# Two pieces of the context's sums per chunk, and sixteen tangents of the first chunk made by GpSimd in wide instructions ahead of those sums

## The chip, the cores and the metric

The kernel runs on one core of a Trainium2 chip. The metric is the device time of one execution in microseconds (us). The engines are named as the profile names them: PE (TensorE matmul), PEld (its weight loads), DVE (VectorE), ACT (ScalarE), POOL (GpSimd), SP (SyncE, which here only issues DMAs). ACTq and POOLq are the sequencers of those engines when they issue a DMA.

## What is computed

Two graph layers over N = 4096 nodes with 128 features. The adjacency matrix `adj` is 4096 x 4096 in float32.

```python
h = maximum(layernorm(x), 0)
# layer 0, hyperbolic: x_tangent is made of h, weight and bias, row by row
h = proj(mobius_add(proj(mobius_matvec(weight, h)), hyp_bias))
x_tangent = logmap0(h)
support_t = adj @ x_tangent
x = x + proj(expmap0(relu(logmap0(proj(expmap0(support_t))))))
h = maximum(layernorm(x), 0)
# layer 1, attention over the edges of adj; its logits need only context
in_fts = context @ W_common.T
left, right = in_fts @ w_left + b_left, in_fts @ w_right + b_right
logits = leaky_relu(left[:, None] + right[None, :], 0.2), -inf where adj <= 0
x = x + relu(softmax(logits) @ h)
```

## The kernel before

There are two phases. **Phase 1** computes `adj @ x_tangent` in eight chunks c of 512 rows. A chunk has 32 units k: DVE turns a block of the adjacency matrix (`turn_block`, L999), PE multiplies it with two blocks of tangents in four matmuls (L716). There are four slots for turned units, so DVE can be at most four units ahead of PE. ACT reads every two turned units (a half, 16 of them in a chunk) and writes the signs of their entries into the mask of the edges (L871); DVE turns unit k only after ACT has signed the half that was in its slot. **Phase 2** is the attention (L749, 2048 matmuls), which starts when phase 1 is over.

Between the halves and units of chunk c stand the steps that finish chunk p = c - 1, at fixed places of each engine's queue. PE transposes the result behind unit 2 (`turn_support`, four matmuls of L703). ACT copies it at half 0 and squares it at half 4; DVE reduces the squares behind units 12 and 13 (L1139, which sets `sums_ready`). POOL then runs `shrink(p)` (L558 to L562; L561 sets `shrunk_ready`). ACT takes a tanh behind half 9 (L839), for which it waits for `shrunk_ready`. POOL runs `residual(p)` (L569 to L573, which sets `x1_ready`) and stores the rows (L589). DVE takes the statistics of those rows behind units 28 to 30 (L1145, L1152), for which it waits for `x1_ready`. POOL runs `affine(p)` (L579 to L582), and ACT normalizes behind half 2 of the chunk after (L848), for which it waits for `affine`. POOL's `load_x` (L596) brings the rows of x for the next chunk.

POOL has a second task: the two sums of the context with 256 weights, for 4096 nodes (`beside`). They are cut into 16 pieces, by turns a product (L492, one instruction on 128 x 2048) and a sum (L501, eight instructions from 128 x 1024 down to 128 x 8). Four small pieces follow: `sums_and_rows`, `store_rows`, `widen_largest`, `exponents`. Pieces 0 to 7 run ahead of `shrink(0)`, then three run in each chunk. The results are first needed where phase 2 starts; two maxima are taken of them on DVE and PE at fixed units, and one exponential on ACT.

The tangents: x_tangent of a block of 128 nodes is `mx * scale + hb * shift`, with one scale and one shift per node. Before, ACT makes `hb * shift` in PSUM (L813, `bias_part`) and DVE the rest (L1117, `tangent`), block by block in the order in which the units of chunk 0 need them: two at each of units 0 to 3, 8 to 11, 16 to 19 and 24 to 27. The sixteen at units 16 to 19 and 24 to 27 are the last two runs of eight.

Every engine takes its queue in order: what stands behind a wait does not run before the wait is over.

Of the kernel before, what the change touches and what calls it, by code (L numbers as in the profile page):

```python
# [40 lines left out]
ALU = mybir.AluOpType  # L41
# [4 lines left out]
P = 128  # L46
Q = 32
NQ = P // Q
L = 4
# [7 lines left out]
XT_AHEAD = 4  # L57
BESIDE = 8
BESIDE_FIRST = 8
HIGH_BY_ACT = 5  # L60
CLIPPED_BY_POOL = 2
LOW, HIGH = range(NQ // 2), range(NQ // 2, NQ)
# [24 lines left out]
def bass_two_graph_layers(nc, x, adj, weight, bias, context, w_common, w_left, b_left, w_right, b_right, out):  # L87
# [3 lines left out]
    NC = N // CH  # L91
    TH = NC * HALVES
    GW = 2 * D + 2
    assert D == P and NC % 2 == 0 and NC >= 4 and w_common.shape == (P, C)

    with ExitStack() as ctx:
# [3 lines left out]
        def sem(name):  # L100
            return ctx.enter_context(nc.semaphore(name))
# [156 lines left out]
        roots_asked, roots_done = sem("roots_asked"), sem("roots_done")  # L258
        act_asked, act_done = sem("act_asked"), sem("act_done")
        tangent_scales, fb_ready, xt_ready = sem("tangent_scales"), sem("fb_ready"), sem("xt_ready")  # L260
        v_made, v_copied = sem("v_made"), sem("v_copied")
        beside_step, nl_stored, factors_ready = sem("beside_step"), sem("nl_stored"), sem("factors_ready")
        r_ready, top_ready = sem("r_ready"), sem("top_ready")
# [177 lines left out]
        def _(pool):  # L441
# [89 lines left out]
            def scaled_weights():  # L531
                pool.wait_ge(exponentials_done, 1)
                two = factors[:, 2:4, :].rearrange("p a k -> p (a k)")
                tt(two, two, constants[:, 1:2].broadcast_to([P, 2 * NK]), ALU.mult).then_inc(factors_ready, 1)

            part_order = [last_part] + list(range(last_part))
            turns = [(w, part) for part in part_order for w in range(2)]

# [47 lines left out]
            def store_x1(p):  # L586
                pool.wait_ge(x1_ready, p + 1)
                for b in range(NQ):
                    pool.dma_start(out_n[p, b], xk[b * Q:(b + 1) * Q]).then_inc(x1_stored, 16)  # L589
# [10 lines left out]
            for l in range(L):  # L600
                pool.wait_ge(cx_in[l], 16 * NQ)
            pool.wait_ge(tangent_scales, 1)
            for n in range(BESIDE_FIRST):
                beside(n)
            for p in range(NC - 1):
                shrink(p)
                beside(BESIDE_FIRST + 3 * p + 0)
                if p == NC - 2:
                    scaled_weights()
                residual(p)  # L610
                store_x1(p)
                beside(BESIDE_FIRST + 3 * p + 1)
                affine(p)
                beside(BESIDE_FIRST + 3 * p + 2)
                load_x(p + 1)

            pool.wait_ge(weight_cols, 1)
# [40 lines left out]
        def _(pe):  # L658
# [47 lines left out]
            def product(c, parity):  # L706
                number = isinstance(c, int)
                if not number or c >= 2:
                    pe.wait_ge(support_copied, c - 1)
                for k in range(NK):  # L710
                    pe.wait_ge(block_turned, c * NK + k + 1)
                    if number and c == 0:
                        pe.wait_ge(xt_ready, tangent_order.index(blocks_of(c, k)[1]) + 1)
                    l, h = run_and_half(c, k // L)
                    for j in range(2):
                        mm = pe.matmul(acc[parity][:, h], xt[:, tangent_order.index(blocks_of(c, k)[j]), :],  # L716
                                       turned[:, k % TSLOTS, j * (CH // 2):(j + 1) * (CH // 2)],
                                       start=(l == 0 and k % L == 0 and j == 0),
                                       stop=(l == L - 1 and k % L == L - 1 and j == 1))
                    mm.then_inc(block_multiplied, 1)  # L720
                    if k == 2 and not (number and c == 0):
                        turn_support(c - 1)
                    if k == 0 and c == NC // 2 + 1:
                        pe.wait_ge(top_widened, 1)
                        pe.matmul(ps_top, top_wide, ident[:], start=True, stop=True).then_inc(top_spread, 1)
            for c_ in range(NC):
# [33 lines left out]
        def _(act):  # L760
# [94 lines left out]
            def signs(c, parity):  # L855
                number = isinstance(c, int)
                acc_of[0] = acc[1 - parity]
                steps = {}
                if c >= 1:
                    copy, squares, tanh, _ = post_steps(c - 1)  # L860
                    steps = {0: copy, 4: squares, 9: tanh}
                if c >= 2:
                    steps[2] = post_steps(c - 2)[3]
                if c == NC - 2:
                    steps[7] = exponentials
                mc = mask[:, c].rearrange("p (s l) (h i) -> p l h s i", l=L, h=2)
                for half in range(TH):
                    act.wait_ge(block_turned, c * NK + HB * (half + 1))
                    slots = half % HALVES * HB
                    (l, h), s = run_and_half(c, half // HALVES), half % HALVES * L  # L870
                    nc.scalar.activation(mc[:, l, h, s:s + L],  # L871
                                         turned[:, slots:slots + HB, :].rearrange("p s (j i) -> p (s j) i", j=2),
                                         ACT.Sign, bias=constants[:, 4:5], scale=EDGE_SCALE).then_inc(
                        half_signed, 1)
                    if number and c == 0:
                        for n in range(XT_AHEAD + half * HB, min(NK, XT_AHEAD + (half + 1) * HB)):
                            bias_part(n)
                    if half in steps:
                        steps[half]()
                    if half % HALVES == HALVES - 1:  # L880
                        tile = behind[c * NC + half // HALVES]
                        if tile is not None:
                            load_tile(act, tile // NC, tile % NC, HIGH)
# [63 lines left out]
        def _(dve):  # L947
# [210 lines left out]
            def turn(c, parity):  # L1158
                number = isinstance(c, int)
                steps = {} if number and c == 0 else post_steps(c - 1)  # L1160
                for k in range(NK):
                    if not (number and c == 0 and k < TSLOTS):
                        turn_block(c, k)
                    if number and c == 0 and k // L % 2 == 0:
                        for k_ in blocks_of(c, k):
                            tangent(tangent_order.index(k_))
                    if k in steps:
                        steps[k]()
                    if c == NC // 2 and k == 15:
                        dve.wait_ge(r_ready, 1)  # L1170
                        v.reduce_max(extreme[:, 0:1], r_col[:], AX_X).then_inc(top_ready, 1)
                        dve.wait_ge(neg_ready, 1)
                        v.transpose(neg_rows, neg_l).then_inc(neg_turned, 1)
                    if c == NC // 2 + 1 and k == 3:
                        dve.wait_ge(top_spread, 1)
                        v.reduce_max(extreme[:, 1:2], ps_top, AX_X).then_inc(top_ready, 1)
            for c in range(NC):
# [145 lines left out]
```

## Time and profile before

| | |
|---|---|
| median of 3 runs | 556.22 us (555.71 to 556.75) |
| the profiled execution | 554.63 us, of which its span is 552.8 us |
| PE busy | 480.3 us (87%) |
| DVE busy | 447.1 us (81%) |
| ACT busy | 314.0 us (57%) |
| POOL busy | 271.7 us (49%) |
| phase 1 on PE (L716) | 50.7 to 291.9 us |
| phase 2 on PE (L749) | from 300.3 us |

PE is busy nearly all the time of both phases, so what counts is where it starts, where it waits in between, and how fast its clock runs. The share of POOL is an average: it is nearly full from 57 to 186 us and has little to do later in phase 1.

### The profile page before, as it was taken

What the parts mean: (1) busy time and instruction counts of PE and PEld (TensorE: products, weight loads), DVE (VectorE), ACT (ScalarE), POOL (GpSimd) and SP (SyncE); (2) the same over time, 40 slices, a digit from 0 to 9 for tenths busy, and PEclk for the clock granted to TensorE, in tenths of its full rate; (3) what the DMA queues carried; (4) which work ended last, traced back from release to release, by engine and by line L of the source; (5) the groups of instructions that cost most, each with busy time, mean ns of one, the idle gap of its engine ahead of it and who ended that gap; (6) DMA issues with size and microseconds to landing.
All of it is one profiled execution on the core that took longest, in us unless ns stands there. A gap on an engine that the chain in (4) does not pass through costs nothing.

```text
span 552.8 us, 9390 instructions
## 1 busy us (share of the span) xinstructions
PE 480.3 (87%) x3209; PEld 413.2 (75%) x3209; DVE 447.1 (81%) x907; ACT 314.0 (57%) x466; POOL 271.7 (49%) x348
## 2 busy tenths in 40 slices
PE   1733879999999999999994777899999999999995
PEld 1622758877787788888883556788888888888884
DVE  3997878777787798888888899968788787878763
ACT  1584767748586778686866632535353535353521
POOL 6840899999999675535357996202020202020200
PEclk9985999999999999999997879999999999999998
DMA  7899999999999999998970000110101010101010
GB/s 171 186 234 223 252 300 301 275 280 266 311 289 320 260 332 320 338 293 218 273 194 20 22 18 28 32 40 20 39 18 41 13 46 8 52 2 38 1 39 20
DMA packets 91851, 84.75 MB, mean 153 GB/s; under 512 B 7552, under 2 KB 89728, under 8 KB 91808
## 3 DMA queue, kind: packets, MB, share of 16 engines
q1 hardware_dynamic: 56032, 48.64, 35.4%
q10 hardware_dynamic: 33424, 31.20, 20.5%
q0 software_dynamic: 2352, 4.35, 2.9%
q8 instruction: 25, 0.41, 0.3%
q14 instruction: 18, 0.15, 0.1%
HBM read 79.96 MB, written 4.21 MB: 152 GB/s over the span
## 4 chain that ended last, share of the span: by engine, by line
PE 54%; POOL 24%; DVE 7%; SPq 7%; issue 3%; DMA 3%; ACT 2%; ACTq 0%; POOLq 0%; DVEq 0%
PE ps L749 35%; PE ps L716 19%; POOL mask L501 8%; POOL mask L492 7%; SPq L382 3%; SPq L299 2%; DVE room L1234 2%; DMA mask<-in_L_gnn_context_dram 2%; DVE room L1201 2%; SPq L373 2%; DVE room L1185 1%; POOL out_dram L589 1%; POOL post L559 1%; POOL xk L596 1%; DVE room L1208 1%
## 5 line engine op out<-in xcount | busy, mean ns | idle before, releaser
L716 PE MATMUL ps<-room 128*128 128x256 f32 x1024 | 227.9, 382 | 28.5 <-DVE room L1117 22.7
L749 PE MATMUL ps<-room 128*128 128x258 f16 x2048 | 232.3, 276 | 20.5 <-POOL room L629 15.0
L749 PEld LDWEIGHTS ps<-room 128*128 128x128 fp8e4 x2048 | 200.5, 98 | 52.3 <-issue 16.0
L716 PEld LDWEIGHTS ps<-room 128*128 128x128 f32 x1024 | 193.4, 191 | 60.6 <-DVE room L999 27.5
L871 ACT ACTIVATE mask<-room,constants 128x1024 int8<-128x1024 f32 x128 | 146.1, 1145 | 59.0 <-DVE room L999 56.3
L999 DVE STREAM_TRANSPOSE room<-room 128x512 f32<-128x512 f32 x184 | 124.5, 697 | 19.8 <-PE ps L716 11.2
L643 POOL TENSOR_TENSOR h_room<-h_room 128x512 f32<-128x512 f32 x7 | 8.9, 1275 | 146.3 <-DVE post L1275 146.3
L1201 DVE SCALAR_TENSOR_TENSOR room<-mask,constants,room 128x512 int32<-128x512 int32 x64 | 64.5, 1007 | 10.8 <-ACT room L919 10.8
L919 ACT ACTIVATE room<-relu_u,r_col 128x512 int8<-128x512 f32 x64 | 42.0, 713 | 40.6 <-PE ps L749 40.6
L919 ACT ACTIVATE room<-room,r_col 128x512 int8<-128x512 f32 x62 | 40.9, 712 | 34.5 <-PE ps L749 34.5
L999 DVE STREAM_TRANSPOSE room<-mask 128x512 f32<-128x512 f32 x72 | 48.9, 697 | 8.6 <-PE ps L716 4.2
L1208 DVE SCALAR_TENSOR_TENSOR room<-mask,constants,room 128x512 int32<-128x512 int32 x64 | 48.3, 754 | 0.3
L492 POOL TENSOR_TENSOR mask<-mask,h_room 128x2048 f32<-128x2048 f32 x8 | 36.4, 4544 | 22.9 <-DMA mask<-in_L_gnn_context_dram 22.5
L501 POOL TENSOR_TENSOR mask<-mask 128x1024 f32<-128x1024 f32 (+6 forms) x56 | 45.0, 804 | 4.2
L1185 DVE TENSOR_SCALAR room<-room,r_col 128x512 int8<-128x512 f32 x66 | 36.6, 598 | 9.3 <-PE ps L749 9.3
L940 ACT ACTIVATE h_room<-ps,factors 128x258 f32<-128x258 f32 x32 | 15.2, 477 | 48.7 <-PE ps L749 47.7
L1185 DVE TENSOR_SCALAR room<-relu_u,r_col 128x512 int8<-128x512 f32 x64 | 32.1, 542 | 9.9 <-PE ps L749 9.9
L1264 DVE SCALAR_TENSOR_TENSOR h_room<-ps,factors,h_room 128x258 f32<-128x258 f32 x32 | 15.2, 484 | 16.8 <-ACT h_room L940 16.1
L596 POOL DMA_DIRECT2D xk<-in_x_dram x32 | 18.1, 571 | 20.5 <-ACT h_room L848 19.9
L848 ACT ACTIVATE h_room<-xk,post 128x128 f32<-128x128 f32 x32 | 13.1, 481 | 16.0 <-POOL post L582 16.0
L589 POOL DMA_DIRECT2D out_dram<-xk x32 | 18.3, 582 | 2.4 <-POOL xk L573 2.4
L1234 DVE SCALAR_TENSOR_TENSOR room<-h_room,factors,room 128x128 f16<-128x128 f32 x32 | 16.7, 581 | 0.0
(160 smaller groups left out, 343.1 us busy)
## 6 DMA issues: line engine op xcount, KB each, us to landing
room<-in_adj_dram SPq DMA_DIRECT2D x100, 256.0 KB, 7.6
room<-in_adj_dram ACTq DMA_DIRECT2D x84, 256.0 KB, 8.3
mask<-in_adj_dram SPq DMA_DIRECT2D x40, 256.0 KB, 8.1
mask<-in_adj_dram ACTq DMA_DIRECT2D x32, 256.0 KB, 9.0
mask<-in_L_gnn_context_dram SPq DMA_DIRECT2D x16, 256.0 KB, 11.7
xk<-in_x_dram POOLq DMA_DIRECT2D x32, 64.0 KB, 6.4
out_dram<-xk POOLq DMA_DIRECT2D x32, 64.0 KB, 4.8
h_room<-out_dram SPq DMA_DIRECT2D x32, 64.0 KB, 2.4
```

Of the source, the lines that this page charges most:

```text
L492: side(tt(room_of, cx[:, ks, :], v_rows[:, w, :].unsqueeze(1).broadcast_to([P, BESIDE, C]), ALU.mult))
L501: side(tt(dst, room_of[:, :, 0:n], room_of[:, :, n:2 * n], ALU.add))
L589: pool.dma_start(out_n[p, b], xk[b * Q:(b + 1) * Q]).then_inc(x1_stored, 16)
L716: mm = pe.matmul(acc[parity][:, h], xt[:, tangent_order.index(blocks_of(c, k)[j]), :], turned[:, k % TSLOTS, j * (CH // 2):(j + 1) * (CH / ...
L749: mm = pe.matmul(ps[:, 2 * t + w, 0:GW], part[slot(c, g)][:, kk, t * P:(t + 1) * P], G[w][:, k, :], start=(k == 0), stop=(k == NK - 1))
L871: nc.scalar.activation(mc[:, l, h, s:s + L], turned[:, slots:slots + HB, :].rearrange("p s (j i) -> p (s j) i", j=2), ACT.Sign, bias=const ...
L919: ins = nc.scalar.activation(signs_of[slot(c, g)][:, kk, :], nl[parity], ACT.Sign, scale=-1.0, bias=r_col[:, k:k + 1])
L999: v.transpose(turned[:, k % TSLOTS, :].rearrange("p (j r i) -> p j r i", j=2, r=RH), loaded[slot_of[c * NC + g]][:, :, 2 * l * Q:2 * (l + ...
L1185: ins = v.tensor_scalar(signs_of[slot(c, g)][:, kk, :], nl[parity], r_col[:, k:k + 1], -1.0, ALU.is_gt, ALU.mult)
L1201: v.scalar_tensor_tensor(out=neg_words[n], in0=edges_of(c, g), scalar=ones, in1=neg_words[n], op0=ALU.bitwise_and, op1=ALU.bitwise_and).th ...
L1208: v.scalar_tensor_tensor(out=pos_words[n], in0=edges_of(c, g), scalar=ones, in1=neg_words[n], op0=ALU.bitwise_and, op1=ALU.bitwise_xor).th ...
L1234: v.scalar_tensor_tensor(out=G[1][:, k, D:2 * D], in0=h2[:, k, :], scalar=s1_col[:, k:k + 1], in1=G[1][:, k, 0:D], op0=ALU.mult, op1=ALU.s ...
```

## The change

GpSimd makes the last sixteen tangents of the first chunk, as two runs of eight blocks. A run is three instructions on 128 x 1024: `mx * scale`, `hb * shift` into a part of `x_in` that is free by then, and their sum. Both runs stand in POOL's queue behind the same waits as the first piece of the context's sums and ahead of that piece. DVE and ACT make only the first sixteen (`POOL_FROM` = 16); PE waits for `xt_by_pool` instead of `xt_ready` at the units of the last two runs.

In POOL's loop over the chunks, two pieces run in each instead of three, and `residual` and `store_x1` follow `shrink` directly; before, a piece stood between `shrink` and `residual`. Pieces 8 to 19 then take six chunks instead of four, and the two maxima, their spreading on PE and the exponential are moved later to match: DVE's from chunk 4, unit 15 and chunk 5, unit 3 to chunk 6, unit 6 and chunk 7, unit 6; PE's (L725) from chunk 5, unit 0 to chunk 7, unit 3; ACT's from chunk 6, half 7 to chunk 7, half 10.

```diff
+RUNS_BY_POOL = 2
+    POOL_FROM = (L - RUNS_BY_POOL) * NK // L
...
+            wide_bias = x_in[:, NK // 2:NK // 2 + NK // L, :]
+
+            def tangents(run):
...
+                n = run * NK // L
+                ks, rows = slice(run, NK, L), xt[:, n:n + NK // L, :]
...
+                done = run - (L - RUNS_BY_POOL)
+                if done:
+                    pool.wait_ge(xt_by_pool, done)
+                scale, shift = (sv[:, m, ks].unsqueeze(2).broadcast_to([P, NK // L, D]) for m in (13, 14))
+                tt(rows, mx[:, ks, 0:D], scale, ALU.mult).then_inc(scaled_by_pool, 1)
+                tt(wide_bias, hb.unsqueeze(1).broadcast_to([P, NK // L, D]), shift, ALU.mult).then_inc(scaled_by_pool, 1)
+                pool.wait_ge(scaled_by_pool, 2 * done + 2)
+                tt(rows, rows, wide_bias, ALU.add).then_inc(xt_by_pool, 1)
...
             pool.wait_ge(tangent_scales, 1)
+            for run in range(L - RUNS_BY_POOL, L):
+                tangents(run)
             for n in range(BESIDE_FIRST):
                 beside(n)
             for p in range(NC - 1):
                 shrink(p)
-                beside(BESIDE_FIRST + 3 * p + 0)
+                residual(p)
+                store_x1(p)
+                beside(BESIDE_FIRST + 2 * p + 0)
                 if p == NC - 2:
                     scaled_weights()
-                residual(p)
-                store_x1(p)
-                beside(BESIDE_FIRST + 3 * p + 1)
                 affine(p)
-                beside(BESIDE_FIRST + 3 * p + 2)
+                beside(BESIDE_FIRST + 2 * p + 1)
                 load_x(p + 1)
...
-                        for n in range(XT_AHEAD + half * HB, min(NK, XT_AHEAD + (half + 1) * HB)):
+                        for n in range(XT_AHEAD + half * HB, min(POOL_FROM, XT_AHEAD + (half + 1) * HB)):
                             bias_part(n)
...
-                            tangent(tangent_order.index(k_))
+                            if tangent_order.index(k_) < POOL_FROM:
+                                tangent(tangent_order.index(k_))
```

**POOL, where the context has landed.** Before, the first piece (`L492`) follows the loads of x for chunk 0.

```order
L483 COPY mask<-h2_room 128x256 [waits context_weights_in]
L596 DMA xk<-in_x_dram 32x4x128 x4
L492 TENSOR_TENSOR mask<-mask,h2_room 128x2048 [waits context_loaded_2,context_loaded_3,context_loaded_1,tangent_scales,context_loaded_0,v_copied]
L501 TENSOR_TENSOR mask<-mask 128x8x128 [waits beside_step]
```

Now (L550, L551 and L553 are the three instructions of a run, L495 is the product of the context):

```order
L486 COPY mask<-h2_room 128x256 [waits context_weights_in]
L615 DMA xk<-in_x_dram 32x4x128 x4
L550 TENSOR_TENSOR room<-mask 128x1024 [waits context_loaded_2,context_loaded_3,context_loaded_1,tangent_scales,context_loaded_0,v_copied]
L551 TENSOR_TENSOR mask<-mask 128x1024
L553 TENSOR_TENSOR room<-room,mask 128x1024 [waits scaled_by_pool]
L550 TENSOR_TENSOR room<-mask 128x1024 [waits xt_by_pool]
```

Six wide instructions stand ahead of the eight pieces that come before `shrink(0)`.

**POOL, the steps for chunk 0, which run during chunk 1.** Before, a product stands between `shrink` and `residual`, and a sum behind the store.

```order
L561 TENSOR_TENSOR post<-post 128x4 [waits post_step]
L562 TENSOR_TENSOR post<-post,powers 128x4
L492 TENSOR_TENSOR mask<-mask,h_room 128x2048 [waits post_step]
L569 TENSOR_SCALAR post<-post 128x4 [waits tanh_ready,beside_step]
L570 TENSOR_TENSOR post<-post 128x4 [waits post_step]
L571 TENSOR_TENSOR relu_u<-relu_u,post 128x512 [waits post_step]
L573 TENSOR_TENSOR xk<-relu_u,xk 128x512 [waits xk_loaded,post_step]
L589 DMA out_dram<-xk 32x4x128 [waits x1_ready]
L589 DMA out_dram<-xk 32x4x128 x3
L501 TENSOR_TENSOR mask<-mask 128x8x128
```

Now:

```order
L580 TENSOR_TENSOR post<-post 128x4 [waits post_step]
L581 TENSOR_TENSOR post<-post,powers 128x4
L588 TENSOR_SCALAR post<-post 128x4 [waits tanh_ready,post_step]
L589 TENSOR_TENSOR post<-post 128x4 [waits post_step]
L590 TENSOR_TENSOR relu_u<-relu_u,post 128x512 [waits post_step]
L592 TENSOR_TENSOR xk<-relu_u,xk 128x512 [waits xk_loaded,post_step]
L608 DMA out_dram<-xk 32x4x128 [waits x1_ready]
L608 DMA out_dram<-xk 32x4x128 x3
L495 TENSOR_TENSOR mask<-mask,h_room 128x2048
```

The product has moved behind the store, so `x1_ready` no longer waits for it.

**ACT, halves 8 to 11 of chunk 1.** The place of the tanh is the same before and now; only the line numbers differ. Now:

```order
L895 ACTIVATE mask<-room,constants 128x4x256 [waits block_turned] x2
L863 ACT_TABLE_LOAD
L863 ACTIVATE post<-post 128x4 [waits shrunk_ready]
L302 DMA room<-in_adj_dram 32x8x256 x2
L895 ACTIVATE mask<-room,constants 128x4x256 [waits block_turned] x2
```

The signs of half 10 and of all later halves stand behind the wait for `shrunk_ready`, which POOL sets in `shrink(0)`.

## Rows read from the trace of the kernel before

**Rows 1.** The page, chain that ended last, its shares by engine:

```profile
PE 54%; POOL 24%; DVE 7%; SPq 7%; issue 3%; DMA 3%; ACT 2%; ACTq 0%; POOLq 0%; DVEq 0%
```

**Rows 2.** Timeline of PE: start us, us, what, count, [idle before, releaser]:

```profile
50.73 11.46 PE L716 MATMUL ps<-room 128*128 128x256 f32 x44 [17.26 <-DVE room L1117]
63.82 6.28 PE L716 MATMUL ps<-room 128*128 128x256 f32 x28 [1.63 <-DVE room L1117]
...
89.42 0.60 PE L703 MATMUL ps<-ident,room 128*128 128x128 f32 x4
...
119.35 0.60 PE L703 MATMUL ps<-ident,room 128*128 128x128 f32 x4
...
210.07 0.60 PE L703 MATMUL ps<-ident,room 128*128 128x128 f32 x4
...
238.14 0.60 PE L703 MATMUL ps<-ident,room 128*128 128x128 f32 x4
```

**Rows 3.** Waits, 44 to 88 us: who waited for whom, us, times, longest:

```profile
PE ps L716 <- DVE room L1117: 22.7, 6, 17.3
```

**Rows 4.** Waits, whole span:

```profile
ACT h_room L848 <- POOL post L582: 16.0, 4, 9.4
DVE stats L1145 <- POOL xk L573: 7.6, 3, 2.6
```

**Rows 5.** Timeline of POOL, first piece and `shrink(0)`:

```profile
57.02 4.54 POOL L492 TENSOR_TENSOR mask<-mask,h_room 128x2048 f32<-128x2048 f32 x1 [22.46 <-DMA mask<-in_L_gnn_context_dram]
61.63 6.08 POOL L501 TENSOR_TENSOR mask<-mask 128x1024 f32<-128x1024 f32 x7
...
101.25 0.24 POOL L558 TENSOR_SCALAR post<-post 128x8 f32<-128x8 f32 x1
...
103.69 0.20 POOL L561 TENSOR_TENSOR post<-post 128x4 f32<-128x4 f32 x1
```

**Rows 6.** Groups of POOL by shape: count | busy us, mean ns of one | idle before:

```profile
L492 POOL TENSOR_TENSOR mask<-mask,h_room 128x2048 f32<-128x2048 f32 x8 | 36.4, 4544 | 22.9 <-DMA mask<-in_L_gnn_context_dram 22.5
L501 POOL TENSOR_TENSOR mask<-mask 128x1024 f32<-128x1024 f32 x8 | 18.9, 2368 | 0.4
...
L648 POOL TENSOR_TENSOR h_room<-h_room 128x512 f32<-128x512 f32 x7 | 9.9, 1408 | 8.1 <-ACT h_room L933 8.1
...
L571 POOL TENSOR_TENSOR relu_u<-relu_u,post 128x512 f32<-128x512 f32 x8 | 8.3, 1041 | 0.6
```

**Rows 7.** Timeline of ACT, halves 9 and 10 of chunk 1:

```profile
104.48 0.20 ACT L839 ACTIVATE post<-post 128x4 f32<-128x4 f32 x1
105.40 1.15 ACT L871 ACTIVATE mask<-room,constants 128x1024 int8<-128x1024 f32 x1 [0.71 <-issue]
```

**Rows 8.** Timeline of DVE, unit 24 of chunk 1 and two more:

```profile
106.68 1.90 DVE L999 STREAM_TRANSPOSE room<-room 128x512 f32<-128x512 f32 x3 [1.24 <-ACT mask L871]
```

**Rows 9.** Busy us by stretch: PE, PEld, DVE, ACT, POOL, PEclk, DMA share, GB/s:

```profile
50.00:53.80 3.80, 3.07 (x7) 2.52 (x8) 1.83 (x8) 3.80 (x9) 0.00 (x0) 0.50 1.13 225
```

**Rows 10.** Timeline of POOL in chunk 6, where no piece runs:

```profile
241.51 2.24 POOL L596 DMA_DIRECT2D xk<-in_x_dram  x4 [6.62 <-ACT h_room L848]
246.58 0.25 POOL L558 TENSOR_SCALAR post<-post 128x8 f32<-128x8 f32 x1 [2.84 <-DVE post L1139]
...
249.16 1.04 POOL L562 TENSOR_TENSOR post<-post,powers 128x4 f32<-128x4 f32 x1
252.15 0.23 POOL L569 TENSOR_SCALAR post<-post 128x4 f32<-128x4 f32 x1 [1.94 <-ACT post L839]
...
255.43 2.29 POOL L589 DMA_DIRECT2D out_dram<-xk  x4 [0.30 <-POOL xk L573]
261.04 0.22 POOL L579 TENSOR_SCALAR post<-mv 128x4 f32<-128x4 f32 x1 [3.32 <-DVE mv L1152]
...
262.77 0.19 POOL L582 TENSOR_TENSOR post<-post 128x4 f32<-128x4 f32 x1
```

**Rows 11.** Groups of DVE: count | busy us, mean ns of one | idle before:

```profile
L1117 DVE SCALAR_TENSOR_TENSOR room<-mask,ps 128x128 f32<-128x128 f32 x32 | 9.8, 341 | 7.5 <-ACT ps L813 7.5
```

More of the change, by code:

```diff
@@ L260, in bass_two_graph_layers @@
         tangent_scales, fb_ready, xt_ready = sem("tangent_scales"), sem("fb_ready"), sem("xt_ready")
+        scaled_by_pool, xt_by_pool = sem("scaled_by_pool"), sem("xt_by_pool")
         v_made, v_copied = sem("v_made"), sem("v_copied")
@@ L534, in scaled_weights @@
                 tt(two, two, constants[:, 1:2].broadcast_to([P, 2 * NK]), ALU.mult).then_inc(factors_ready, 1)
+            wide_bias = x_in[:, NK // 2:NK // 2 + NK // L, :]
+            def tangents(run):
+                n = run * NK // L
+                ks, rows = slice(run, NK, L), xt[:, n:n + NK // L, :]
+                assert tangent_order[n:n + NK // L] == list(range(NK))[ks]
+                done = run - (L - RUNS_BY_POOL)
[6 more added lines that the diff above has]
+                tt(rows, rows, wide_bias, ALU.add).then_inc(xt_by_pool, 1)
             part_order = [last_part] + list(range(last_part))
@@ L712, in product @@
                     if number and c == 0:
-                        pe.wait_ge(xt_ready, tangent_order.index(blocks_of(c, k)[1]) + 1)
+                        n = tangent_order.index(blocks_of(c, k)[1])
+                        if n < POOL_FROM:
+                            pe.wait_ge(xt_ready, n + 1)
+                        else:
+                            pe.wait_ge(xt_by_pool, (n - POOL_FROM) // (NK // L) + 1)
                     l, h = run_and_half(c, k // L)
@@ L722, in product @@
                         turn_support(c - 1)
-                    if k == 0 and c == NC // 2 + 1:
+                    if k == 3 and c == NC - 1:
                         pe.wait_ge(top_widened, 1)
@@ L863, in signs @@
                     steps[2] = post_steps(c - 2)[3]
-                if c == NC - 2:
-                    steps[7] = exponentials
+                if c == NC - 1:
+                    steps[10] = exponentials
                 mc = mask[:, c].rearrange("p (s l) (h i) -> p l h s i", l=L, h=2)
@@ L1165, in turn @@
                         for k_ in blocks_of(c, k):
-                            tangent(tangent_order.index(k_))
+                            if tangent_order.index(k_) < POOL_FROM:
+                                tangent(tangent_order.index(k_))
                     if k in steps:
                         steps[k]()
-                    if c == NC // 2 and k == 15:
+                    if c == NC - 2 and k == 6:
                         dve.wait_ge(r_ready, 1)
@@ L1173, in turn @@
                         v.transpose(neg_rows, neg_l).then_inc(neg_turned, 1)
-                    if c == NC // 2 + 1 and k == 3:
+                    if c == NC - 1 and k == 6:
                         dve.wait_ge(top_spread, 1)
```

## The prediction

> **What bounds the kernel now.** I read the chain that ended last first: it lies on PE for 54% of the span and on POOL for 24% [rows 1]. POOL is only half busy over the span, so a chain that runs through it says that it is full in one stretch and that others wait for it there. That stretch is the first half of phase 1, so next I read PE's timeline over phase 1 [rows 2]. A chunk without waits is seen late: from the transposition of the support in chunk 5 to that in chunk 6, 210.07 to 238.14, it is 28.07 us. That is 0.43 us for the transposition and 27.64 us for 32 units, 0.864 us a unit. The chunks before that are longer: chunk 1 to chunk 2, 89.42 to 119.35, is 29.93, 1.9 us more; the three from there to chunk 5, 119.35 to 210.07, are 90.72, 6.5 us more than 3 x 28.07. The waits say why: DVE waits for `x1_ready` of POOL before its statistics, 7.6 us in three chunks, and ACT for POOL's `affine`, 16.0 us in four places, the longest of them 9.4 us [rows 4]. Behind those waits stand DVE's turning and ACT's signs, without which PE runs dry.
>
> In chunk 0 PE waits for the tangents: six waits for DVE's L1117 with 22.7 us, the longest 17.3 us [rows 3], which is the one before the first matmul [rows 2]. The other five make 5.4 us. One of them, 1.63 us ahead of 63.82, stands at unit 11 (44 matmuls, four a unit, are done by then), in the half that the change leaves alone.
>
> So there is about 3.8 us to win in the second half of chunk 0 and up to 6.5 us in chunks 2 to 4, 10.3 us in all. The question is what POOL's new work costs.
>
> **POOL's new work.** Six instructions on 128 x 1024 are added. The rows have one of that size, the first step of a sum, at 2.37 us; the product of the context takes 4.54 us for 2048, so 2.27 for 1024; a multiplication by a factor that is broadcast along the row, as the scales are here, takes 1.04 us for 512, so 2.08 [rows 6]. I take 2.08 for `mx * scale`, 2.27 for `hb * shift` and 2.37 for the sum: 6.7 us a run. Between dependent instructions lie 0.07 us (57.02 + 4.54 = 61.56, next start 61.63) [rows 5]; with four such waits the two runs take 13.8 us. Bounds: all six at the rate of L571 is 6 x 2.08 = 12.5; all six at the rate of L648, the dearest row of the kind, is 6 x 2.82 = 16.9 us [rows 6].
>
> They come in time for PE. POOL's first instruction starts at 57.02, when the context has landed [rows 5], and nothing before that is changed. Run one is ready near 64, run two near 71. PE takes unit 16 about 20 matmuls after 63.82, at 68.1, and unit 24 at 75. So PE doesn't wait for them, and the 3.8 us of chunk 0 are won: the transposition in chunk 1 comes at 85.6 instead of 89.42. DVE and ACT lose sixteen instructions each. A tangent on DVE takes 0.34 us [rows 11], so that is 5.5 us of DVE's time, of which PE sees only those 3.8 us.
>
> The Trainium skill advises against such a move: "GPSIMD Engine Reference", section "4.1 Engine selection", gives elementwise work to VectorE and puts GpSimd at about half its speed for operations with two inputs. The trace has it worse than that, 13.8 us for what costs DVE 5.5 and ACT about as much beside it. By itself the rule only compares engine time, which would make the change a loss of 8.3 us of engine time; the sum here goes by who waits for POOL.
>
> **Who waits for POOL.** Everything behind the six instructions is late by 13.8 us. POOL has no idle time from 57.02 to `shrink(0)` at 101.25: eight pieces fill it. `shrink(0)` therefore starts at 115.05, and L561, which sets `shrunk_ready`, ends at 103.89 + 13.8 = 117.7 instead of 103.89 [rows 5].
>
> ACT waits for that in chunk 1, behind half 9. Before, this wait cost nearly nothing: tanh at 104.48, signs of half 10 at 105.40, DVE turns unit 24 at 106.68 and has it done 0.7 us later, 3.5 us after `shrunk_ready` [rows 7, 8], just when PE needs it (89.42 + 0.43 + 21 x 0.864 = 107.99). There is no slack in the row before, and nothing in the change moves the tanh or takes a piece out of the eight. Now PE has finished unit 23 at 85.6 + 0.43 + 18.1 = 104.2, ACT hasn't signed half 10, DVE may not turn unit 24, and all three stand. PE resumes at 117.7 + 3.5 = 121.2 us: a wait of 17.0 us. What was won in chunk 0 only makes it longer; the moment at which PE resumes is set by POOL alone. Of the 3.5 us some 0.6 could go, as the DMA issues of ACTq between tanh and signs meet idle queues.
>
> PE then restarts from a long rest. The row for that is the start of phase 1: behind 17.26 us of idleness [rows 2] the granted clock was 0.50 from 50.0 to 53.8 us, that is 1.2 GHz [rows 9], and the first 44 matmuls took 11.46 us instead of 44 x 0.216 = 9.5 [rows 2]. Here too there are 44 matmuls from unit 24 of chunk 1 to the transposition in chunk 2 (8 units and 3). It comes at 121.2 + 11.46 = 132.7 us, where before it was 119.35: **+13.3 us**. The clock's part in this is 2.0 us; bounds are none, and 4 us if it stays low for about twice as long.
>
> The Trainium skill names the same behaviour in "TensorE: Matmul & The Clock Gate", section "What's actually happening": an idle array is clocked at half rate until it has worked for a while. A kernel that opens a hole in the matmuls pays for the hole and the restart; with the row above that is 17.0 and 2.0 us.
>
> **Chunks 2 to 4.** Here the change gives something. I lay POOL's work of a chunk along the times of chunk 6, counted from PE's transposition at 238.14 [rows 2, 10]: `shrink` can start at +8.4 (246.58), `residual` at +14.0 (252.15), the store ends at +19.6, `affine` can start at +22.9 (261.04). `shrink` takes 3.6 us (246.58 to 250.20), `affine` 1.9 (261.04 to 262.96), a product 4.6, a sum 6.1 for its first seven steps and 0.3 for the last, 6.4 in all, 6.6 with the waits around them [rows 5, 10]. With pieces: `shrink` to +12.1, wait for tanh, `residual` 3.0 us to +17.0 and the store to +19.6, a product 4.6 us to +24.2, `affine` 1.9 us to +26.1, a sum to +32.7, `load_x` 2.6 us to +35.3. The next `shrink` is due at 28.07 + 8.4 = +36.5. It fits, with 1.2 us to spare, and in the first such chunk too: from 115.05, shrink, residual, store, product, affine, sum and load end at 140.1, where shrink(1) is due at 132.7 + 8.4 = 141.1. `x1_ready` comes at +17.0, well ahead of the statistics at some +20, and `affine` is done 2 us before the next chunk's transposition, while ACT needs it behind half 2, after that. So the waits of rows 4 in chunks 2 to 4 go, and with them 90.72 - 3 x 28.07 = 6.5 us. What is left between 132.7 and the end of phase 1 is six chunks at PE's own pace.
>
> **Costed at nothing.** The moved maxima, PE's one matmul for them and the exponential are as many as before; the matmul moves from chunk 5 to chunk 7, which gives 0.2 us back to the sum, since the 90.72 counted it. Their inputs are ready a chunk ahead, except that POOL waits for DVE in chunks 6 (before `store_rows`) and 7 (before `exponents`) until unit 6, then has 2.1 to 2.9 us and `load_x` before `shrink`: it ends at about +9, ACT's tanh has slack to +13. If that cover failed, a chunk would lose 1 to 2 us. SP's and ACT's DMA queues are not moved past anything. Phase 2 starts from the same steps in the same order.
>
> **The sum.** +13.3 (chunk 1) - 6.5 (chunks 2 to 4) + 0.2 = **+7.0 us**. The profiled execution took 554.63 us, so its like would take 561.6. It lay 1.6 us under the median of 556.22; against the median I predict **563.2 us**.
>
> **Rivals.** (1) *The delay is small and the gains win: faster than before.* The mechanism is the same wait of ACT at half 9, with a short delay of POOL. With a delay of D the transposition in chunk 2 comes at 103.89 + D + 3.5 + 11.46, which is D - 0.5 us later than 119.35, and the change is worth D - 0.5 - 6.5 + 0.2 = D - 6.8 us. It turns at D = 6.8, 1.1 us for each of the six instructions; at half the price of L571, 1.04 us each and D = 6.5 with the waits, the time is 555.9, at a third 553.8. For it speaks only that no row has these operands (a factor broadcast on both sides); against it all four rows of rows 6 lie at 2.0 to 2.8 us for 1024. (2) *The gain of chunks 2 to 4 doesn't come.* One microsecond of spare in a chunk is little; if the pieces stretch or `load_x` lands late, `shrink` slips past ACT's tanh in each of three chunks, and waits of 1 to 2 us each stay as before. Without any gain the time is 563.2 + 6.5 = 569.7, with half of it 566.4. Against it: tanh has 2.6 us of slack behind `shrink`, `x1_ready` 3 us or more. (3) *The wide instructions are dear*, at L648's rate or above, by contention with DVE's turning: +3.1 us at 16.9, 566.3. (4) *The restart is cheap*: no low clock and 0.6 us less of DMA issue, 560.6.
>
> **Chances.** Forecast, with (4) as its lower part: 0.65. (3): 0.13. (2): 0.14. (1): 0.05, and 0.03 that it comes out level. The range: down by 1.3 (POOL at its lower bound), 0.6 and 2.0, to 559.3; up over (3) and half of (2), and the clock's 2 us, to 567.5. Forecast, (3) and some half of (2) lie in it, 0.8 in all. A measurement of this kernel tells about 0.2% (1.1 us) from no change: faster 0.05, same 0.03, slower 0.92.
>
> **What would show it.** In PE's timeline a wait of 15 to 19 us in the middle of chunk 1, ended by DVE's turning, which ended its own by ACT, which waited at the tanh for POOL's `shrink`; granted clock 0.50 for some us behind it; transpositions at about 85.6 and 132.7, then every 28.07 us; no wait of DVE's statistics for POOL. In POOL's groups, L550, L551 and L553 at 2.0 to 2.8 us each. I am wrong if `shrink(0)` starts before 109 us, if PE's wait is ended by something else, or if the chunks from 2 on stay near 30 us.

## The result and the profile after

The changed kernel takes 563.39 us (median of 4 runs, 563.02 to 564.97) against 556.49 us of the kernel before, run beside it (555.71 to 557.91): a ratio of 1.0131, 95% interval 1.0107 to 1.0155. It is slower by 6.9 us. 563.2 was predicted, 7.0 above the median known then. The profiled execution took 563.34 us with a span of 561.5, where that of before took 554.63 and 552.8. So the two profiles are 8.7 us apart where the medians are 6.9 apart: the profile of before lies 1.9 us below its median, that of the changed kernel at its own.

PE's timeline of the changed kernel answers to [rows 2]; L740 is the product and L723 the transposition.

```profile
50.77 12.09 PE L740 MATMUL ps<-room 128*128 128x256 f32 x44 [17.25 <-DVE room L1141]
64.49 20.96 PE L740 MATMUL ps<-room 128*128 128x256 f32 x96 [1.63 <-DVE room L1141]
85.28 0.60 PE L723 MATMUL ps<-ident,room 128*128 128x128 f32 x4
85.72 18.30 PE L740 MATMUL ps<-room 128*128 128x256 f32 x84
119.49 11.79 PE L740 MATMUL ps<-room 128*128 128x256 f32 x44 [15.47 <-DVE room L1023]
131.11 0.60 PE L723 MATMUL ps<-ident,room 128*128 128x128 f32 x4
...
159.18 0.60 PE L723 MATMUL ps<-ident,room 128*128 128x128 f32 x4
...
215.31 0.60 PE L723 MATMUL ps<-ident,room 128*128 128x128 f32 x4
...
271.44 0.60 PE L723 MATMUL ps<-ident,room 128*128 128x128 f32 x4
...
298.22 0.66 PE L723 MATMUL ps<-ident,room 128*128 128x128 f32 x4 [0.69 <-ACT room L851]
306.89 9.37 PE L773 MATMUL ps<-room 128*128 128x258 f16 x64 [8.02 <-POOL room L649]
```

Three things can be read off it. In chunk 0 only the waits for tangents ahead of the first matmul and at unit 11 are left, and chunk 1's transposition comes at 85.28 instead of 89.42. In chunk 1, 84 matmuls after the transposition, that is behind unit 23, PE waits 15.47 us. From 131.11 to 271.44 the transpositions are 28.07 us apart, and chunks 2 to 4 take 215.31 - 131.11 = 84.20 us instead of 90.72.

The chain from POOL to PE in that wait, in three timelines of the changed kernel. POOL, from its first wide instruction to `shrink(0)` and the addition that sets `x1_ready` (L592), answers to [rows 5]:

```profile
57.20 1.91 POOL L550 TENSOR_TENSOR room<-mask 128x1024 f32<-128x1024 f32 x1 [22.60 <-DMA mask<-in_L_gnn_context_dram]
59.07 1.91 POOL L551 TENSOR_TENSOR mask<-mask 128x1024 f32<-128x1024 f32 x1
61.06 2.35 POOL L553 TENSOR_TENSOR room<-room,mask 128x1024 f32<-128x1024 f32 x1
...
69.68 4.54 POOL L495 TENSOR_TENSOR mask<-mask,h_room 128x2048 f32<-128x2048 f32 x1
...
113.88 0.24 POOL L577 TENSOR_SCALAR post<-post 128x8 f32<-128x8 f32 x1
...
116.33 0.20 POOL L580 TENSOR_TENSOR post<-post 128x4 f32<-128x4 f32 x1
...
119.32 1.28 POOL L592 TENSOR_TENSOR xk<-relu_u,xk 128x512 f32<-128x512 f32 x1
```

ACT, tanh and the signs of half 10 [rows 7]:

```profile
99.06 1.28 ACT L863 ACT_TABLE_LOAD   x1
116.56 0.21 ACT L863 ACTIVATE post<-post 128x4 f32<-128x4 f32 x1 [16.22 <-POOL post L580]
116.57 0.82 ACTq L302 DMA_DIRECT2D room<-in_adj_dram  x2
117.44 1.15 ACT L895 ACTIVATE mask<-room,constants 128x1024 int8<-128x1024 f32 x1 [0.67 <-issue]
```

DVE, units 24 to 27 of chunk 1 [rows 8]:

```profile
118.72 2.49 DVE L1023 STREAM_TRANSPOSE room<-room 128x512 f32<-128x512 f32 x4 [17.41 <-ACT mask L895]
```

POOL works without a pause to 116.5; ACT waits 16.22 us for it, DVE 17.41 for ACT, PE 15.47 for DVE. One late engine stops three, and each row names only its neighbour, so the chain has to be followed over three timelines.

The granted clock (the third number from the end of a line, as a share of 2.4 GHz) in the wait, behind it and then, as in [rows 9]:

```profile
104.00:119.00 15.00, 0.01 (x1) 0.00 (x0) 0.28 (x1) 1.77 (x3) 13.77 (x17) 0.59 0.42 72
119.50:123.00 3.50, 3.50 (x8) 2.85 (x9) 2.79 (x6) 2.43 (x3) 3.20 (x5) 0.50 1.04 210
124.00:131.00 7.00, 7.00 (x34) 6.17 (x33) 6.11 (x16) 5.08 (x5) 6.68 (x6) 1.00 1.02 255
```

PE comes back at half clock, 1.2 GHz. In the 3.50 us of the second line it is busy all the time and gets through 8 matmuls, so it waits for no turned unit there; each matmul simply takes twice as long. It needs 131.11 - 119.49 = 11.62 us for 44 matmuls that take 9.5 at full clock.

### The profile page after: what moved, and what is told of

It reads as the page before. It is cut to its first block, busy times and chain, and to the rows that moved or that the text cites. A ratio compares the mean times of both kernels' runs of the same rounds, so it can differ in the third digit from the quotient of the medians.

```text
span 561.5 us, 9365 instructions
## 1 busy us (share of the span) xinstructions
PE 479.0 (85%) x3209; PEld 415.3 (74%) x3209; DVE 446.3 (79%) x891; ACT 311.1 (55%) x450; POOL 285.4 (51%) x354
## 4 chain that ended last, share of the span: by engine, by line
PE 65%; POOL 13%; DVE 8%; SPq 7%; DMA 3%; issue 3%; ACT 2%; ACTq 0%; POOLq 0%; DVEq 0%
PE ps L773 35%; PE ps L740 30%; POOL mask L504 4%; POOL mask L495 3%; SPq L385 3%; SPq L302 2%; DVE room L1259 2%; DMA mask<-in_L_gnn_context_dram 2%; DVE room L1226 2%; SPq L376 2%; DVE room L1210 1%; DVE room L1233 1%; POOL room L553 1%; POOL post L578 1%; POOL room L550 1%
## 5 line engine op out<-in xcount | busy, mean ns | idle before, releaser
L740 PE MATMUL ps<-room 128*128 128x256 f32 x1024 | 227.7, 384 | 34.4 <-DVE room L1141 18.9
L740 PEld LDWEIGHTS ps<-room 128*128 128x128 f32 x1024 | 196.4, 193 | 63.2 <-DVE room L1023 34.0
L1023 DVE STREAM_TRANSPOSE room<-room 128x512 f32<-128x512 f32 x184 | 126.8, 702 | 38.4 <-ACT mask L895 18.6
L495 POOL TENSOR_TENSOR mask<-mask,h_room 128x2048 f32<-128x2048 f32 x8 | 36.4, 4548 | 0.3
```

The source lines that it names most:

```text
L495: side(tt(room_of, cx[:, ks, :], v_rows[:, w, :].unsqueeze(1).broadcast_to([P, BESIDE, C]), ALU.mult))
L1023: v.transpose(turned[:, k % TSLOTS, :].rearrange("p (j r i) -> p j r i", j=2, r=RH), loaded[slot_of[c * NC + g]][:, :, 2 * l * Q:2 * (l + ...
```

## The experiments

Theory A: the whole loss comes from POOL being late at `shrink(0)`; everything else in the change is good or neutral. Its rivals are that the late POOL is hidden and something else stops PE; that the order with two pieces a chunk wins only because the long wait lets POOL catch up; that the slow restart is the four slots filling again; and that the place of the tanh is the cost. The differences below are to the kernel before, run beside each on the same chip; its median lay at 554.78, 556.22 and 557.10 us.

**Each half alone.** The edit of the first is one number:

```diff
-RUNS_BY_POOL = 2
+RUNS_BY_POOL = 0
```

> Half of the change: no tangents by GpSimd (RUNS_BY_POOL = 0), but two pieces a chunk, residual ahead of them, and the moved maxima. My theory: the whole loss comes from POOL's six wide instructions, so shrink(0) is back at about 101.2 us, ACT's tanh in chunk 1 waits for nothing that PE sees, the 1.9 us of chunk 1 and the 6.5 us of chunks 2 to 4 are won, and some 1.3 us are lost at the opening of phase 2, as in the changed kernel: 556.5 - 8.4 + 1.3 + 0.2 = about 549.6 us. Rival (the later chunks ran at 28.07 us only because the long wait in chunk 1 let POOL catch up): those chunks stay near 30 us and the time is 555 to 557.

Measured: 548.62 us against 554.78, ratio 0.9873 (0.9838 to 0.9909), so 6.2 us faster, and 548.91 against 557.10 when it was run again (e9). PE's timeline of e1_pieces_alone from chunk 1 on:

```profile
92.33 0.60 PE L723 MATMUL ps<-ident,room 128*128 128x128 f32 x4
...
120.39 0.60 PE L723 MATMUL ps<-ident,room 128*128 128x128 f32 x4
...
148.46 0.60 PE L723 MATMUL ps<-ident,room 128*128 128x128 f32 x4
```

There is no wait for a turned unit left from chunk 1 to chunk 4, and no long wait was needed for it: the rival falls. All 8.4 us of the waits in chunks 1 to 4 are gone. Whether one piece less in a chunk or `residual` ahead of the piece does it, no run separates. The profiled execution gives 2.9 us of them back in chunk 0 (92.33 against 89.42), where the code is that of before: 1.2 us in the first 44 matmuls (12.67 against 11.46) and 1.7 us in the last 32, which the last section shows. In e9 it is 2.5 us (91.95).

The second half alone takes the loop of before and the old places of the maxima, with the runs of tangents kept:

```diff
                 shrink(p)
-                residual(p)
-                store_x1(p)
-                beside(BESIDE_FIRST + 2 * p + 0)
+                beside(BESIDE_FIRST + 3 * p + 0)
                 if p == NC - 2:
                     scaled_weights()
+                residual(p)
+                store_x1(p)
+                beside(BESIDE_FIRST + 3 * p + 1)
                 affine(p)
-                beside(BESIDE_FIRST + 2 * p + 1)
+                beside(BESIDE_FIRST + 3 * p + 2)
                 load_x(p + 1)
...
```

> The other half: the sixteen tangents by GpSimd, with the loop of three pieces a chunk, a piece between shrink and residual, and the maxima at their old places. My theory: shrink(0) at 113.9 us as in the changed kernel, the same wait of PE in chunk 1, a second one of 1 to 2 us behind unit 28 (residual waits for the product again), and chunks 2 to 4 stay at 29.5 to 31.3 us: 556.5 + 12 to 13.5 = about 569 us. Rival (the long wait absorbs the pieces' waits of chunks 2 to 4): 563 to 565.

Measured: 568.61 us against 554.78, ratio 1.0234 (1.0197 to 1.0271), 13.8 us slower. PE's timeline of e2_tangents_alone (L741 is the product, L724 the transposition):

```profile
120.34 6.41 PE L741 MATMUL ps<-room 128*128 128x256 f32 x20 [14.86 <-DVE room L1024]
127.25 5.74 PE L741 MATMUL ps<-room 128*128 128x256 f32 x24 [0.50 <-DVE room L1024]
132.82 0.60 PE L724 MATMUL ps<-ident,room 128*128 128x128 f32 x4
...
223.38 0.60 PE L724 MATMUL ps<-ident,room 128*128 128x128 f32 x4
```

The long wait is there, the second one is 0.5 us where I expected 1 to 2, and chunks 2 to 4 take 90.56 us, as in the kernel before (90.72), so the long wait doesn't absorb theirs. The halves add up: -6.2 and +13.8 make +7.6, and the change makes +6.9. The tangents made by POOL cost about 14 us where the order around them gives back 6 to 8.

**How the time follows POOL's delay.**

```diff
+                tt(x_in[:, 24:32, :], hb.unsqueeze(1).broadcast_to([P, NK // L, D]), shift, ALU.mult)
                 tt(wide_bias, hb.unsqueeze(1).broadcast_to([P, NK // L, D]), shift, ALU.mult).then_inc(scaled_by_pool, 1)
```

> The changed kernel with one more wide instruction in each of the two runs (hb * shift once more, into unused room): POOL is 2 x 1.91 = 3.8 us later at shrink(0). My theory, by which PE's return in chunk 1 is set by POOL alone: PE's wait grows from 15.5 to 19.3 us and the time by 3.8 us to 567.2. Rival (another engine or a transfer ends that wait, POOL's lateness is hidden): within 0.5 us of 563.4.

Measured: 565.51 us against 554.78, 10.7 us slower than before, where the changed kernel was 6.9 and, run again, 6.6 slower (e5, 562.80 against 556.22). So two instructions of 1.91 us cost 3.8 to 4.1 us. The 567.2 I wrote stood on a median of before that was 1.7 us higher. In the profile `shrink(0)` starts at 118.53 instead of 113.88, 4.65 us later: 1.0 us of that is POOL's own start, as the context landed later, and the rest the two instructions.

```profile
58.21 1.91 POOL L550 TENSOR_TENSOR room<-mask 128x1024 f32<-128x1024 f32 x1 [23.51 <-DMA mask<-in_L_gnn_context_dram]
...
118.53 0.24 POOL L578 TENSOR_SCALAR post<-post 128x8 f32<-128x8 f32 x1
```

PE's return moves by the same 4.65 us, from 119.49 to 124.14. PE's wait grew by 0.5 us only, where I expected 3.8, since PE itself came to unit 24 4.2 us later, for another reason:

```profile
64.07 8.01 PE L741 MATMUL ps<-room 128*128 128x256 f32 x36 [1.63 <-DVE room L1142]
74.69 14.90 PE L741 MATMUL ps<-room 128*128 128x256 f32 x60 [2.61 <-DVE room L1024]
89.43 0.60 PE L724 MATMUL ps<-ident,room 128*128 128x128 f32 x4
89.87 18.30 PE L741 MATMUL ps<-room 128*128 128x256 f32 x84
124.14 12.38 PE L741 MATMUL ps<-room 128*128 128x256 f32 x44 [15.97 <-DVE room L1024]
```

That is the cleanest sign of who sets the time: the gain of chunk 0 is gone in this execution (89.43, as before), and PE's return isn't later for it, for PE only waits from a later moment. The time of return is POOL's. DVE's timeline of the same kernel tells what took most of the gain, the late landing of the fourth block of rows of the matrix, which unit 20 needs:

```profile
73.92 2.49 DVE L1024 STREAM_TRANSPOSE room<-mask 128x512 f32<-128x512 f32 x4 [4.55 <-DMA mask<-in_adj_dram]
```

In the changed kernel this wait is 1.03 us, in e5 1.5, in e2 2.9, in e3, e6 and e8 4.0 to 4.4. Behind PE's wait of 2.61 us the granted clock was 0.50 from 75 to 78 us, and the 60 matmuls took 14.90 us instead of 13.0: the rest of the gain.

**The restart.**

```diff
+                    if number and c == 1 and k == 24:
+                        for _ in range(30):
+                            pe.matmul(ps[:, 4, 0:2 * D], xt[:, 0, :], xt[:, 1:3, :].rearrange("p a d -> p (a d)"),
+                                      start=True, stop=True)
                     pe.wait_ge(block_turned, c * NK + k + 1)
```

> The changed kernel, with 60 extra matmuls (128x256, into a free bank) ahead of unit 24 of chunk 1, where PE waits 15.5 us; they take about 13 us of that wait and nothing reads them. My theory: they keep the granted clock at 1.00, the 44 matmuls from unit 24 to the next transposition take 9.5 to 9.8 us instead of 11.6, and the time falls by about 2 us to 561.4. Rival (the slow restart is the four slots filling again behind DVE and ACT, not the clock): the 44 matmuls take 11 us or more, 563.4 us.

The first run (e3) had 60 in place of 30, which was too many. It took 571.91 us against 554.78: a call on float32 is two matmuls in the trace, so PE was busy with 120 of them to 133.8 us, 13 us past the moment at which it could have gone on. Its 44 matmuls then took 9.49 us, so the clock could be read, the time could not.

> As e3_fill_the_hole with 30 calls instead of 60: a call on float32 turned out to be two matmul instructions of 0.216 us, so 60 calls took 26 us and outlasted the wait; 30 take 13 us and fit into it. My theory (clock): the granted clock stays at 1.00, the 44 matmuls from unit 24 on take 9.5 us instead of 11.6 to 12.4, 2 to 2.5 us less than e5_changed_again. Rival (slots that fill again): 11 us or more, no difference to e5.

Measured: 560.57 us (558.28 to 561.95) against 556.22, ratio 1.0078 (1.0051 to 1.0105), 2.2 us less than e5_changed_again (562.80, 561.80 to 563.05) beside it in the medians, though single executions of the two overlap. PE's timeline of e6_fill_30, where L733 is the filling:

```profile
108.10 13.11 PE L733 MATMUL ps<-room 128*128 128x256 f32 x60
121.05 9.66 PE L744 MATMUL ps<-room 128*128 128x256 f32 x44
130.55 0.60 PE L723 MATMUL ps<-ident,room 128*128 128x128 f32 x4
```

and its granted clock in the stretch of the filling and behind it:

```profile
107.50:120.50 13.00, 13.00 (x62) 11.45 (x61) 0.60 (x1) 2.09 (x3) 11.69 (x18) 1.00 0.43 78
121.00:130.00 9.00, 9.00 (x43) 7.92 (x43) 8.44 (x22) 7.15 (x7) 8.45 (x9) 1.00 1.05 261
```

9.50 us from 121.05 to the transposition instead of 11.62 to 12.2. DVE began on unit 24 at 119.90 and had it done some 0.4 us before the filling ended, so the slots were nearly as empty as in the changed kernel, and with the clock up the restart costs nothing. Together with the line above, where PE at half clock was never without work, this shows that it was the clock, and that it was worth 2.1 us in those 44 matmuls. The two profiles show only 1.1 us of it at the transposition (130.55 against 131.64 in e5) and at the end, since in e6 POOL started 0.7 us later and the filling outlasted the wait by 0.4. In "TensorE: Matmul & The Clock Gate", section "What's actually happening", the Trainium skill says that an idle array is clocked at 1.2 GHz and a busy one at 2.4; the trace agrees, with 0.50 behind the idle wait and 1.00 behind the filled one.

**The place of the tanh.**

```diff
-                    steps = {0: copy, 4: squares, 9: tanh}
+                    steps = {0: copy, 4: squares, 13 if c == 1 else 9: tanh}
```

> The changed kernel with ACT's tanh of chunk 1 behind half 13 instead of half 9, so ACT signs four more halves before it waits. My theory: POOL's lateness stays and the next wait for it takes over, DVE's for x1_ready ahead of its statistics at unit 28: PE stops behind unit 28 instead of unit 23, returns at about 122 us, and the transposition in chunk 2 comes at about 129 us instead of 131.1: 2 us less than e5. Rival (the place of the tanh in ACT's queue is the whole cost): PE's wait goes, 10 us or more below e5.

Measured: 558.86 us against 556.22, 3.9 us less than e5, where I expected 2. DVE's timeline of e8_tanh_later, and PE's:

```profile
121.21 0.49 DVE L1169 BATCH_NORM_STATS2 stats<-xk 128x6 f32<-128x128 f32 x2 [11.98 <-POOL xk L592]
```

```profile
122.36 7.14 PE L740 MATMUL ps<-room 128*128 128x256 f32 x24 [10.48 <-DVE room L1023]
129.34 0.60 PE L723 MATMUL ps<-ident,room 128*128 128x128 f32 x4
```

ACT no longer stops anyone; the next wait for POOL takes its place. PE gets five units further and waits 10.5 instead of 15.6 us. Of the 3.9 us the timeline shows 2.3 at chunk 2's transposition (131.64 in e5, 129.34 here). The rest lies in phase 2, where the two profiles differ by clock (0.68 from 360 to 365 us in e5, 1.00 here); I count it as unexplained. The rival falls: 10 us were not to be had, as the whole of `shrink` and `residual` is late, not the tanh.

**A version with a part of both.** One run of tangents, seven pieces ahead of `shrink(0)`, and the last sum between `shrink(4)` and `residual(4)`:

```diff
-RUNS_BY_POOL = 2
-BESIDE_FIRST = 8
+RUNS_BY_POOL = 1
+BESIDE_FIRST = 7
+PIECES = (((), (7,), (8,)), ((), (9,), (10,)), ((), (11,), (12,)), ((), (13,), (14,)), ((15,), (), (16,)),
+         ((), (17, 18), (19,)), ((), (), ()))
...
                 shrink(p)
+                for n in PIECES[p][0]:
+                    beside(n)
                 residual(p)
                 store_x1(p)
-                beside(BESIDE_FIRST + 2 * p + 0)
+                for n in PIECES[p][1]:
+                    beside(n)
...
                 affine(p)
-                beside(BESIDE_FIRST + 2 * p + 1)
+                for n in PIECES[p][2]:
+                    beside(n)
                 load_x(p + 1)
```

> A version meant to keep a part of both: one run of eight tangents by GpSimd (6.3 us) and seven pieces instead of eight ahead of shrink(0) (one sum less, 6.6 us), so that shrink(0) starts at about 101 us as before; the last sum stands between shrink(4) and residual(4), the four small pieces behind it. My theory (only POOL's lateness at shrink(0) costs): no wait in chunk 1 that PE sees, all chunks near 28.07 us, and 0 to 1.9 us won in chunk 0: as e1_pieces_alone or up to 1.9 us faster, 6.2 to 8 us below before. Rival (tangents by POOL cost by themselves, by contention or late transfers): slower than before or level with it.

Measured: 546.85 us against 556.22, ratio 0.9847 (0.9820 to 0.9875): 9.4 us faster than the kernel before. `shrink(0)` starts at 100.7 us and the chunks take 28.06 to 28.37. PE's timeline of e7_one_run_seven_first, where L729 is the transposition:

```profile
73.60 14.05 PE L746 MATMUL ps<-room 128*128 128x256 f32 x64 [1.63 <-DVE room L1147]
87.49 0.60 PE L729 MATMUL ps<-ident,room 128*128 128x128 f32 x4
87.93 28.09 PE L746 MATMUL ps<-room 128*128 128x256 f32 x128
115.86 0.60 PE L729 MATMUL ps<-ident,room 128*128 128x128 f32 x4
```

To weigh it against the pieces alone, both were run again on one chip.

> e1_pieces_alone once more, beside e7's kernel on one chip, in five rounds: the two lay 6.2 and 9.4 us below their own befores, but on different chips. My theory (one run of tangents is worth up to 1.9 us in chunk 0, no more): 7 to 8.4 us below before. Rival (the tangents by GpSimd are worth nothing, as the transfers of chunk 0 take the gain back): level with e10 within 0.5 us.

> e7_one_run_seven_first once more, in five rounds. My theory: 1 to 2 us less than e9. Rival: level with e9 within 0.5 us.

Measured: e9 548.91 us (548.27 to 549.02), ratio 0.9854 (0.9835 to 0.9874); e10 547.44 us over six executions, one of which took 1787.85 (the other five 545.84 to 548.38, median 546.57), ratio 0.9829 (0.9806 to 0.9851). The medians differ by 1.5 to 2.3 us, about what I expected, but the intervals overlap. The two profiles have chunk 1's transposition at 91.95 us in e9 and at 88.28 in e10, which speaks for a gain in chunk 0. What is shown is that a run of tangents on POOL does no harm once `shrink(0)` isn't later for it; that it brings something is likely, and no more.

## Why the prediction held, and where it didn't

- **POOL's six instructions.** Predicted 13.8 us, measured 12.6 (113.88 against 101.25). The sum was 2.36 us (2.37 predicted), but the two products 1.91 us each where I took 2.08 and 2.27. The six together are 4 x 1.91 + 2 x 2.36 = 12.4 us, just under the lower bound of 12.5. This term was mis-sized by its scaling: doubling the row of L571, 1.04 us for 512 with a broadcast factor, gave 2.08, 0.17 more than 1.91, and doubling the sum on 512 that stands in L592, 1.28 us, would give 2.56, 0.20 more than 2.36. So what an instruction costs whatever its size, by these rows an estimated 0.2 us, was counted twice. For `hb * shift` the rate of the context's product was the wrong row, as its factor isn't one value along the row. The 13.8 us that the prediction calls the trace's were its own sum. POOL spent 12.4 us on what had taken DVE 5.5 us and ACT, at 0.35 us for each of sixteen, 5.6; that comparison of engine time says nothing of the 14 us that the kernel lost.
- **From `shrunk_ready` to PE's return.** 3.5 us predicted, 2.96 measured (116.53 to 119.49). The 0.6 us of ACTq's issues that I named as open went, 0.82 us instead of 1.41.
- **PE's wait.** Behind unit 23, ended by DVE, ACT and POOL in the chain that I named; 15.5 us instead of 17.0, by the two terms above. The prediction called the moment of the return POOL's alone, and e4 shows it.
- **Chunk 0.** The transposition came at 85.28 (85.6 predicted). But I said that the 3.8 us of chunk 0 "are won", and this holds only in some executions: of seven profiles of kernels with both runs four have that transposition at 88.8 to 89.5 us and one at 86.75, since the transfer for unit 20 was late and, in the four, the clock fell behind PE's wait for it. It costs nothing here, since POOL sets the return; in a version without the wait it would.
- **The restart.** 2.0 us predicted, 2.1 measured, and shown to be the clock.
- **Chunks 2 to 4.** 6.5 us predicted, 6.5 measured. POOL's work fits into the chunk, with 0.8 us of idle time ahead of `shrink(1)` and 1.4 ahead of `shrink(2)`. The 0.2 us for the moved matmul came too: the last chunk of phase 1 takes 26.55 us from transposition to transposition in e1 and e5, and 26.33 before and in e2, where the matmul stands in chunk 5.
- **The sum.** Up to the end of phase 1 I had +7.0 us, and the trace shows +5.7 (298.22 against 292.53); in e5 it is +6.0. What made up for it I had at nothing: *"Phase 2 starts from the same steps in the same order."* This step failed: the order is the same, but the times are not. PE's first matmul of phase 2 comes 6.6 us later than before, and those from 319 us on 7.0 later. Of this 0.9 us is the wait ahead of phase 2, 8.02 instead of 7.12, and 0.5 us comes in the first stretch behind it. The other 1.7 us to the span's +8.7 is the clock, which went down once more in phase 2, so that the last 1760 matmuls took 195.62 us instead of 193.96:

```profile
359.20:362.40 3.20, 3.20 (x16) 2.26 (x15) 3.20 (x5) 0.15 (x1) 1.36 (x1) 0.50 0.17 34
363.00:550.00 187.00, 187.00 (x1700) 164.47 (x1699) 144.95 (x245) 81.41 (x132) 24.34 (x18) 1.00 0.11 27
```

where in the kernel before the whole stretch ran at 1.00:

```profile
353.00:543.00 190.00, 190.00 (x1728) 167.12 (x1726) 147.76 (x249) 81.29 (x132) 25.09 (x19) 1.00 0.11 27
```

So the match within 0.2 us is better than the working: chunk 1 came out 1.6 us cheaper (the transposition in chunk 2 at 131.11, not 132.7), and the passage into phase 2 and its clock dearer. The wait of 8.02 us is no property of the change: e1, e4, e5 and e8, with the same order at that place, have 7.1 to 7.4. In the changed kernel's profile a transfer for chunk 7 landed late and DVE waited 1.28 us for it at 288.97; e1, e4 and e5 have no such wait there and pass from the last transposition but one to the last in 26.55 us, against 26.78. Whether the clock in phase 2 is touched by the change stays open; the profiles of nine kernels show dips at several places in it. The kernel before has such differences by itself: beside e5 to e8, five of its executions took 555.1 to 555.5 us at a mean granted clock of 0.962 to 0.969, and five took 556.9 to 557.5 at 0.957 to 0.960. Its profile is one of those with the higher clock, and the sum stood on the difference of that profile and the median, so a part of the match is luck.
- **The range.** Its lower end of 559.3 us is the sum of the terms that it names. Its upper end of 567.5 is not: 3.1 for (3), 3.3 for half of (2) and 2 for the clock would make 571.5. The result lay inside by either.
- **Rivals.** (1) put the turning point at a delay of 6.8 us. No run tests just that, but e4 gives the slope beside it, about one microsecond of time for one of delay. (2) and (3) did not occur. Of (4) the 0.6 us of DMA issue came and the clock did not; what a full clock would have given, e6 shows by hand: 2.1 us in the 44 matmuls.

## What to carry to other kernels

An engine that is half busy on average may be full in the one stretch in which its next step is waited for: before work is moved onto it, follow its queue from there to the next thing that others need, since every microsecond moved ahead of that is paid in full where there is no slack, as here, and what PE wins earlier only lengthens its wait. Where a change has two halves, run each alone; here one half was worth 6 to 8 us and the other cost 14. And once the moved work is cut to what the engine has room for, here one run of tangents in place of one piece of the sums, the same idea can be kept without its price.

## What the runs showed that I had not expected

- A wide product on GpSimd with a broadcast factor took 1.91 us for 128 x 1024, both with one and with two broadcast operands (L550, L551), against 2.36 for the sum of two full operands. Whether the broadcast or the operation makes the difference, these rows don't separate; the product of the context, whose second factor changes along the row, took 4.54 us for 2048.
- The granted clock also fell inside chunk 0, after waits of only 1.6 to 2.6 us. In e1_pieces_alone, whose code in chunk 0 is that of before:

```profile
80.00:83.50 3.50, 1.73 (x7) 0.88 (x6) 1.88 (x6) 2.10 (x5) 3.42 (x2) 1.00 1.12 306
84.00:87.00 3.00, 3.00 (x8) 2.37 (x8) 2.03 (x4) 1.78 (x2) 2.84 (x3) 0.50 0.97 260
```

The 32 matmuls there took 8.83 us, where the kernel before took 7.14 behind the same wait; e9, with the code of e1, has 8.80. In e7, where the last waits of chunk 0 are gone, the clock stays up. So the short waits of chunk 0 can cost more than their length. That the one profile of before doesn't show it may be chance; no run settles that.
- With the tangents off its path, chunk 0 meets the transfers next: the last quarter of the block for unit 20 landed at 70.8 us in the changed kernel, and DVE waited for it 1.0 to 4.6 us in the seven profiles of kernels with both runs.
